# Routed experts in tiles of 256 rows: padding to 128, tiles of two halves, and transposing loads issued first

**Trace summary.** How to read it: one execution, slowest core, us unless ns; L and a number is a source line. 1 busy time by engine, 2 the same in 40 slices (tenths; PEclk the granted TensorE clock), 3 DMA queues, 4 the chain that set the end, 5 groups by cost and what they waited for, 6 DMA issues and landing times.

```text
span 653.8 us, 16850 instructions
## 1 busy us (share of the span) xinstructions
PE 537.5 (82%) x4865; PEld 387.6 (59%) x4865; DVE 437.1 (67%) x1067; ACT 340.1 (52%) x652; POOL 314.1 (48%) x282
## 2 busy tenths in 40 slices
PE   5939999997795559698969729999999399999991
PEld 3514344443333347486547618888888279898990
DVE  2976997544368986867586416777777067687780
ACT  4711132222674368175557526666676077676760
POOL 4435699100000330175527723767666436676774
PEclk9959999999797659699999959999999699999996
DMA  7940144703400000032238249999996256657740
GB/s 258 315 153 20 47 146 142 244 16 125 180 0 1 0 2 1 9 108 74 74 108 268 104 106 180 233 207 197 212 216 163 50 118 143 128 123 133 140 94 2
DMA packets 100340, 79.12 MB, mean 121 GB/s; under 512 B 49257, under 2 KB 90658, under 8 KB 100274
## 3 DMA queue, kind: packets, MB, share of 16 engines
q1 hardware_dynamic: 90962, 56.99, 34.7%
q0 software_dynamic: 9312, 21.26, 12.3%
HBM read 34.04 MB, written 36.72 MB: 108 GB/s over the span
## 4 chain that ended last, share of the span: by engine, by line
PE 52%; DVE 17%; issue 9%; POOL 8%; ACT 6%; DMA 4%; SPq 2%; ACTq 1%; POOLq 0%; DVEq 0%
PE bank L1187 12%; PE bank L1188 12%; PE bank L1189 12%; PE bank L1321 4%; PE bank L1261 4%; POOL first_rows L497 4%; PE bank L1231 3%; POOL result L514 2%; DVE st L885 2%; ACT region L616 2%; DVE st L747 1%; DMA region<-first_rows 1%; DVE region L728 1%; ACT region L668 1%; DVE store L790 1%
## 5 line engine op out<-in xcount | busy, mean ns | idle before, releaser
L1187 PE MATMUL bank<-region 128*128 (+3 forms) x1256 | 297.8, 260 | 45.7 <-DMA region<-first_rows 15.1
L1188 PE MATMUL bank<-region 128*128 (+3 forms) x1256 | 301.7, 260 | 0.0
L1189 PE MATMUL bank<-region 128*128 (+3 forms) x1256 | 300.8, 260 | 0.0
L668 ACT ACTIVATE region<-bank,vec 128x256 f32<-128x256 f32 x312 | 130.4, 472 | 102.8 <-PE bank L1189 77.3
L1187 PEld LDWEIGHTS bank<-region 128*128 128x128 f16 (+1 forms) x1256 | 123.7, 98 | 81.7 <-issue 55.4
L1133 DVE TENSOR_TENSOR region<-region 128x512 f16<-128x512 f32 x156 | 108.1, 693 | 85.5 <-ACT region L677 73.3
L1188 PEld LDWEIGHTS bank<-region 128*128 128x128 f16 (+1 forms) x1256 | 123.8, 99 | 29.3 <-issue 6.4
L1189 PEld LDWEIGHTS bank<-region 128*128 128x128 f16 (+1 forms) x1256 | 124.2, 99 | 27.8 <-issue 1.9
L505 POOL DMA_INDIRECT second_rows<-store x78 | 80.7, 1034 | 53.3 <-DVE store L1155 34.9
L514 POOL DMA_INDIRECT result<-store x78 | 81.3, 1043 | 49.2 <-DVE store L1155 28.7
L497 POOL DMA_INDIRECT first_rows<-store,idx x48 | 50.3, 1047 | 35.7 <-DVE store L1073 22.9
(11 more groups left out here) (190 smaller groups left out, 712.6 us busy)
## 6 DMA issues: line engine op xcount, KB each, us to landing
store<-first_rows SPq DMA_DIRECT2D x39, 260.0 KB, 3.9
store<-second_rows SPq DMA_DIRECT2D x39, 132.0 KB, 2.4
weights_cut<-wprep SPq DMA_DIRECT2D x9, 512.0 KB, 3.0
region<-weights_cut SPq DMA_DIRECT2D x1, 4608.0 KB, 14.3
region<-in_adj SPq DMA_DIRECT2D x8, 512.0 KB, 7.5
store<-in_x SPq DMA_DIRECT2D x8, 512.0 KB, 8.4
first_rows<-trash SPq DMA_DIRECT2D x15, 260.0 KB
second_rows<-trash SPq DMA_DIRECT2D x15, 260.0 KB
```

Source lines behind the costliest of these rows:

```text
L668: nc.scalar.activation(h32[:, 2 * T * u + c * TR:2 * T * u + (c + 1) * TR], bank[2 * u + c // 2][:, c % 2 * TR:(c % 2 + 1) * TR], ACT.Gelu ...
L1187: mm(o, lh, rh, start=start, stop=False)
L1188: mm(o, lh, rl, start=False, stop=False)
L1189: return mm(o, ll, rh, start=False, stop=stop)
```

**Timings so far.**

| What | Value |
|---|---|
| median of 3 runs | 654.34 us (653.28 to 655.59) |
| profiled execution | 655.5 us, its span 653.8 us |
| busy TensorE, VectorE, ScalarE, GpSimd | 537.5, 437.1, 340.1, 314.1 us |
| last scatter into the first table starts | 380.48 us |
| first product of routed part one, of part two | 389.45 us, 519.98 us |
| idle TensorE ahead of routed part two | 10.28 us, until the DMA of its rows |
| granted TensorE clock, 400 to 500 us | 1.00 of full speed |
| last GpSimd scatter into the result starts | 644.95 us |

**Task.**

```python
def _L0_ffn_ref(x, Wr, W1s, b1s, W2s, b2s, W1p, b1p, W2p, b2p):
    B, S, D, F, E, K = (8, 1024, 128, 512, 8, 2)
    gelu = lambda t: jax.nn.gelu(t, approximate=False)
    shared = gelu(x @ W1s + b1s) @ W2s + b2s
    rw = jax.nn.softmax(x @ Wr, axis=-1)
    topw, topi = jax.lax.top_k(rw, K)
    topw = topw / jnp.sum(topw, axis=-1, keepdims=True)
    mask = jnp.sum(jax.nn.one_hot(topi, E, dtype=topw.dtype) * topw[..., None], axis=-2)
    h = gelu(jnp.einsum('bsd,edf->bsef', x, W1p) + b1p)
    priv = jnp.einsum('bsef,efd->bsed', h, W2p) + b2p
    routed = jnp.einsum('bsed,bse->bsd', priv, mask)
    return shared + routed
```

**Change tried.** Rows of an expert are padded to 128 instead of 256. Each routed part has 36 tiles: 32 of one expert (256 rows each, as before), and four at the end that consist of two halves of 128 rows, each half with its own expert and place in the table. A tile of halves has two transposing and two plain loads, twice the number of products of half the width in the first layer, and eight GELUs instead of four. `make_tables` makes entries for 32 whole tiles and for 8 halves of each part. At the start of both parts the four transposing loads of the ring are issued ahead of the four plain loads. The diff, cut to its core (the rest carries the new numbering of tiles and entries to the other engines):

```diff
@@ -36,16 +36,19 @@
 HT = NT // HALVES
 TR = 256
 RB = TR // P
-TILES = (TOK + E * (TR - 1)) // TR
+WHOLES = TOK // TR
+MIXED = E // 2
+TILES = WHOLES + MIXED
+ENTRIES = WHOLES + 2 * MIXED
 PHASES = 2
 XGROUPS = ((0, 2), (2, 4), (4, 6), (6, BATCH))
-NR = PHASES * TILES
+NR = PHASES * ENTRIES
 RING4 = 4
 RING8 = 8
+GROUP = RING8
 WHOLE = 8
-GROUP = 6
 RCAP = TOK + TR
-SPARE = TILES - TOK // TR
+SPARE = MIXED
 TAIL = 4
 RW = 2 * D + TAIL
 YW = D + TAIL
@@ -271,6 +274,13 @@
         def four(ap):
             return ap.rearrange("p (j n) -> p j n", j=BT)

+        def parts_of(i):
+            return [i] if i < WHOLES else [WHOLES + 2 * (i - WHOLES) + j for j in range(RB)]
+
+        def landed(ring, ph, i):
+            before = sum(len(parts_of(n)) for n in range(i % ring, TILES, ring))
+            return 16 * (ph * before + sum(len(parts_of(n)) for n in range(i % ring, i + 1, ring)))
+
         def rows_of_tile(t):
             return pay[t * BT // PB].rearrange("p (b n) -> p b n", n=RW)[:, t * BT % PB:t * BT % PB + BT, :]

@@ -366,31 +376,45 @@
                 sp.reg_load(at, table[0:1, n:n + 1])
                 return sp.snap(at, min_val=0, max_val=E * RCAP + (SPARE - 1) * TR)

-            def rows_of(table, g, cols):
-                return table[ds(row_at(tile_row, g), TR), cols]
+            def rows_of(table, n, size, cols):
+                return table[ds(row_at(tile_row, n), size), cols]
+
+            def turn(table, ph, i):
+                u, parts = i % RING4, parts_of(i)
+                size = TR // len(parts)
+                turned_rows = xt_ring[u].rearrange("p (s n) -> p s n", s=2)
+                for j, n in enumerate(parts):
+                    sp.dma_start_transpose(turned_rows[:, :, j * size:(j + 1) * size],
+                                           rows_of(table, ph * ENTRIES + n, size, slice(0, D)).bitcast(f16)).then_inc(xt_loaded[u], 16)
+
+            def load(table, ph, i, rows, cols):
+                r, parts = i % RING8, parts_of(i)
+                out_rows = rows[r].rearrange("p (j n) -> p j n", j=RB)
+                for j, n in enumerate(parts):
+                    if len(parts) == 1:
+                        sp.dma_start(out_rows, rows_of(table, n + ph * ENTRIES, TR, cols).rearrange("(j p) n -> p j n", p=P)
+                                     ).then_inc(rows_loaded[r], 16)
+                    else:
+                        sp.dma_start(out_rows[:, j, :], rows_of(table, n + ph * ENTRIES, P, cols)).then_inc(rows_loaded[r], 16)
+
+            def turn_first(i):
+                if i >= RING4:
+                    sp.wait_ge(up_done, NSH + FC * (i - RING4 + 1))
+                turn(xs, 0, i)

             def load_first(i):
-                u, turn = i % RING4, i // RING4
-                if turn:
-                    sp.wait_ge(up_done, NSH + FC * (i - RING4 + 1))
-                sp.dma_start_transpose(xt_ring[u].rearrange("p (s n) -> p s n", s=2),
-                                       rows_of(xs, i, slice(0, D)).bitcast(f16)).then_inc(xt_loaded[u], 16)
-                r, turn = i % RING8, i // RING8
-                if turn:
-                    sp.wait_ge(passed_on[r], 16 * RB * turn)
-                sp.dma_start(rows_b[r].rearrange("p (j n) -> p j n", j=RB),
-                             rows_of(xs, i, slice(0, RW)).rearrange("(j p) n -> p j n", p=P)).then_inc(rows_loaded[r], 16)
+                if i >= RING8:
+                    sp.wait_ge(passed_on[i % RING8], 16 * RB * (i // RING8))
+                load(xs, 0, i, rows_b, slice(0, RW))
+
+            def turn_second(i):
+                sp.wait_ge(up_done, NSH + FC * (TILES if i < RING4 else TILES + i - RING4 + 1))
+                turn(xs2, 1, i)

             def load_second(i):
-                u, g = i % RING4, TILES + i
-                sp.wait_ge(up_done, NSH + FC * (TILES if i < RING4 else g - RING4 + 1))
-                sp.dma_start_transpose(xt_ring[u].rearrange("p (s n) -> p s n", s=2),
-                                       rows_of(xs2, g, slice(0, D)).bitcast(f16)).then_inc(xt_loaded[u], 16)
-                r, turn = i % RING8, i // RING8
-                if turn:
-                    sp.wait_ge(added[r], 16 * RB * turn)
-                sp.dma_start(y_rows[r].rearrange("p (j n) -> p j n", j=RB),
-                             rows_of(xs2, g, slice(D, RW)).rearrange("(j p) n -> p j n", p=P)).then_inc(rows_loaded[r], 16)
+                if i >= RING8:
+                    sp.wait_ge(added[i % RING8], 16 * RB * (i // RING8))
+                load(xs2, 1, i, y_rows, slice(D, RW))


             sp.wait_ge(tables, 1)
@@ -401,12 +425,20 @@
             for s in range(HALVES):
                 sp.wait_ge(dispatched[s], 16 * HB)
             for i in range(RING4):
+                turn_first(i)
+            for i in range(RING4):
                 load_first(i)
             for i in range(RING4, TILES):
+                turn_first(i)
                 load_first(i)
             for u in range(RING8):
                 sp.wait_ge(passed_on[u], 16 * RB * len(range(u, TILES, RING8)))
-            for i in range(TILES):
+            for i in range(RING4):
+                turn_second(i)
+            for i in range(RING4):
+                load_second(i)
+            for i in range(RING4, TILES):
+                turn_second(i)
                 load_second(i)
             for u in range(RING8):
                 sp.wait_ge(added[u], 16 * RB * len(range(u, TILES, RING8)))
@@ -658,17 +691,19 @@

             experts = Experts(act, RING8, 0)

-            def gelu_routed(ph, i, u, number, chunks):
-                e = experts.of(number)
+            def gelu_routed(ph, i, u, numbers, chunks):
                 g = ph * TILES + i
+                size = TR // len(numbers)
                 for c in chunks:
                     if c % 2 == 0:
                         act.wait_ge(up_done, NSH + FC * g + c + 2)
                         wait_alone(act, lo_done, LSH + FC * (g - 1) + c + 2, act_tick)
-                    nc.scalar.activation(h32[:, 2 * T * u + c * TR:2 * T * u + (c + 1) * TR],
-                                         bank[2 * u + c // 2][:, c % 2 * TR:(c % 2 + 1) * TR], ACT.Gelu,
-                                         bias=vec[:, ds(e * FC + VEC["b1p"][0] + c, 1)],
-                                         scale=1.0 / WSCALE).then_inc(gelu_done, 1)
+                    for j, number in enumerate(numbers):
+                        e = experts.of(number)
+                        ins = nc.scalar.activation(h32[:, 2 * T * u + c * TR + j * size:2 * T * u + c * TR + (j + 1) * size],
+                                                   bank[2 * u + c // 2][:, c % 2 * TR + j * size:c % 2 * TR + (j + 1) * size], ACT.Gelu,
+                                                   bias=vec[:, ds(e * FC + VEC["b1p"][0] + c, 1)], scale=1.0 / WSCALE)
+                    ins.then_inc(gelu_done, 1)

             def high_first(ph, i, u, r):
                 g = ph * TILES + i
@@ -676,30 +711,30 @@
                 wait_alone(act, down_done, NT + g - 1, act_tick)
                 nc.scalar.activation(hb_hi[r % RING4][:, 0:2 * TR], h32[:, 2 * T * u:2 * T * u + 2 * TR], ACT.Copy).then_inc(hi_a, 1)

-            def act_tile(ph, i, r):
-
-                gelu_routed(ph, i, r % 2, r, (0, 1))
-                gelu_routed(ph, i, r % 2, r, (2,))
+            def act_tile(ph, i, r, numbers):
+
+                gelu_routed(ph, i, r % 2, numbers, (0, 1))
+                gelu_routed(ph, i, r % 2, numbers, (2,))
                 high_first(ph, i, r % 2, r)
-                gelu_routed(ph, i, r % 2, r, (3,))
+                gelu_routed(ph, i, r % 2, numbers, (3,))
...
@@ -1025,37 +1060,64 @@
                     ins = nc.vector.tensor_copy(pv[:, :, AT].bitcast(i32), t2[:, k * PB:(k + 1) * PB])
                 ins.then_inc(route_ready, 1)

+            halves, left, at_end, ends_half, delta_half = (X[:, 2 * E * n:2 * E * (n + 1)] for n in range(5))
+            nine = X[:, 10 * E:12 * E + 2]
+
             def make_tables():


                 nc.vector.tensor_copy(trash_at[:, :], run_at[:, :])
                 link(tt(count_of[:, :], run_at[:, :], first_at[:, :], ALU.subtract))
-                sh = TR.bit_length() - 1
-                link(ts(small_i[:, :], count_of[:, :], float(TR - 1), None, ALU.add))
-                link(ts(small_i[:, :], small_i[:, :], sh, sh, ALU.logical_shift_right, ALU.logical_shift_left))
-                link(nc.vector.tensor_copy(padded[:, :], small_i[:, :]))
+                for rows_, size in ((padded, TR), (halves, P)):
+                    sh = size.bit_length() - 1
+                    link(ts(small_i[:, :], count_of[:, :], float(P - 1), None, ALU.add))
+                    link(ts(small_i[:, :], small_i[:, :], sh, sh, ALU.logical_shift_right, ALU.logical_shift_left))
+                    link(nc.vector.tensor_copy(rows_[:, :], small_i[:, :]))
```

(138 more changed lines are left out.)

**Outcome.** Change in run time: -0.37%.

Over 20 runs of each, the kernel went from 654.1 us (652.55 to 656.63) to 652.0 us (647.11 to 655.61). The ratio is 0.9963 with a 95% interval of 0.9945 to 0.9981, or 2.4 us less. The forecast was 646 us, some 8 us less. The time lies in the forecast range, 639.5 to 652.5 us, at its upper end; the direction holds, the size does not.

A forecast was written before the change was run, and what follows sets the result against it. Routed parts were taken as bound per tile, 2.76 us passed along TensorE, ScalarE and VectorE, whatever its rows. Terms -17.5 + 5.5 + 5 - 1.5 = -8.5 us gave 646 us, 8 times in 10 between 639.5 and 652.5.

The forecast's parts named there:

- the direction: Whole kernel: faster by over 0.3% at chance 0.87, within 0.3% at 0.06, slower at 0.07.
- the price of those tiles: Eight tiles of two halves in the routed parts: 0.6 us allowed for each, 5 us in all.
- the doubled work of SyncE's queue: Tiles of halves: queue work per tile doubles from 2.54 to at worst 5.1 us; the ring of four hides most.
- ScalarE's eight GELUs: Tiles of halves: ScalarE makes eight GELUs instead of four, within the 0.6 us allowed per tile.
- The tables: Table building on VectorE: 12 us instead of 6.5, moving the start of the routed part by the whole 5.5 us.
- Six tiles fewer: Routed parts: 39 tiles become 36 in each, saving 16.6 us at 2.76 us a tile, 17.5 with slower stretches.
- leading transposes: Start of both routed parts: transposing loads no longer wait behind plain loads, 1.5 us back.
- The strongest way to lose: Eight half tiles at the doubled issues' pace, 2.3 us extra each, 18.5 in all: about 659.5 us; slower: 0.07.

**Why the prediction was right in direction and wrong in size.**

**Main cause.** The change saves six tiles of 2.8 to 3.0 us and gives that back in the eight tiles of two halves: in the profiled runs the four steps of halves in each part took 20.60 and 17.78 us, the seven steps of whole tiles that they replace 20.63 and 19.84. With the halves' second transposing load and their split first layer taken out together, the kernel took 639.18 us, ratio 0.9798 to the kernel before, where the change has 0.9963: 10.8 us.

**The step that failed** is the price of those tiles: 0.6 us each, 5 us in all, allowed in the forecast. Their eight steps, each counted from one tile's second layer to the next, took 16.2 us more than whole tiles would (38.4 against 22.2), 2.0 us each. It went wrong twice.

- The forecast took the doubled work of SyncE's queue to be mostly hidden by the ring of four. A transposing load of 128 rows takes the queue as long as one of 256, some 1.2 us, so a tile of halves occupies it for 4.9 to 5.8 us in part two against 2.54 before. Four of them stand in a row at the end of each part. With the first layer back at whole products the ring covered the first of the four and no more: in part two the others waited 0.95, 1.81 and 2.67 us for their loads. With one transposing load for each such tile the kernel took 645.86 us, 4.4 us less than the change.
- The forecast did not price TensorE's queue at all. Half the width and twice the count looks like the same work: 24 products of 0.056 us against 12 of 0.109. But each group of three products works out two weight addresses from the expert's register. In whole tiles of the changed kernel it shows behind a fetch of experts (four groups 0.25 us apart, 599.76 to 600.57 us in the trace) and mostly not elsewhere; in tiles of halves three products start at 0.167 us and fall to 0.25 us within the tile. That products of 256 rows otherwise hide this work, and that the queue then has none left in hand, is read from this order, not shown by a run. With the experts of these tiles fixed when the program is built, and one transposing load, the ratio was 0.9802 (639.14 us) and these tiles stepped at 2.79 us in part two, against 0.9895 (645.86 us) and 3.3 to 5.7 us with experts from registers.

Because the two limits lie close together, taking away one shows little of the other: the load alone gave 4.4 us, the split first layer alone 0.9, both 10.8. The 0.9 is small for one more reason: in that run TensorE's granted clock fell to 0.50 with the waits for loads, which made the first layer of the last tile take 2.26 us in part one and 2.54 in part two, where 1.32 is the time at 1.00. In the change itself the clock fell so once, at the end of part one.

The second layer of these tiles pays for registers too. The last two steps of each part, with no first layer in them, took 5.44 and 5.27 us in the change, 4.39 and 3.55 before, and 3.90 in both parts with the experts fixed.

**The direction was in part luck.** The 29 steps of whole tiles ahead of the halves took 5.9 us less in both parts together than before (170.70 against 176.58), and no term of the forecast has this. The kernel before with its tables built twice shows the old time (176.84), the four variants of the changed kernel near the new one (170.8 to 172.7). In part two the slow steps come every eight tiles instead of every six; TensorE now fetches eight experts at once instead of six. That this is the cause was not tried alone. As the kernel gained only 2.4 us, it would likely have ended slower without those 4 to 6 us (an estimate from the traces).

**ScalarE's eight GELUs**, the first cost named in the forecast for these tiles, was not a limit in the change: ScalarE waits 1.1 to 2.3 us for TensorE ahead of them. With fixed experts it runs almost without a break, at 2.79 us a tile.

**The tables** were forecast at 12 us, 5.5 us more than before, moving the routed parts whole. They take 12.19 us, and GpSimd's wait behind them grew from 7.38 to 13.08 us; building the old tables twice, 6.46 us more of VectorE, made the kernel before 7.5 us slower (5.9 to 9.1). That bears the path out: VectorE, then the shared output, then scatters without a break.

**Six tiles fewer and leading transposes** were forecast at -17.5 and -1.5 us. With the tables' +5.5 that makes -13.5 us without the halves, and the kernel with one transposing load and a whole first layer measured 13.2 us less than before (11.6 to 14.8). The agreement is in part luck: the sum lacks the gain of the whole tiles, and that kernel still pays 3.5 us in its eight steps (25.7 against 22.2). The leading transposes shortened the start of part one by 1.19 us and that of part two by nothing: there the wait fell from 0.70 to 0.16 us, but TensorE ran 21 of the first two tiles' 24 products at a granted clock of 0.50 (1.2 GHz), where it had been 16.

**The end.** Of the slow tiles in part two some is regained: GpSimd's scatters ran behind in the kernel before, their last one starting 7.60 us after the last tile's second layer began (637.35 to 644.95), and 5.69 us after it now (634.27 to 639.96), as GpSimd catches up while TensorE is slow. With the experts fixed, and the tiles fast again, it is 7.7 us.

**The strongest way to lose**, tiles of halves at the pace of the doubled issues, is what came about in size: they cost 16.2 us more than whole tiles in the profiled run where that rival had 18.5. It named only the doubled issues, and TensorE's queue was as much of it. Its 659.5 us did not come, since the whole tiles and the end gave some back. It should have been the likely case.

**To carry to other kernels.**

When a tile is split, price each queue that issues its work, and not only the engine that does it: count the DMA issues, and the register-addressed operands, of the small tile, at the cost of one whatever its size. Where a few odd tiles stand in a row, a ring covers only the first ones; compare the queue's time for one tile with the pace, and not with the ring. When two limits lie close together, remove both before the cost of either is judged. When a sum comes out, still compare each term with its stretch of the trace: here a gain without a term stood against a cost that was too small.

**What the runs showed of the hardware.**

The queue's time for a transposing load does not fall from 256 rows to 128. The changed kernel's loads of part two, 32 of 256 rows and 8 of 128 rows under one line, lie between 1175 and 2057 ns with a median of 1197 ns, so no load of 128 rows took under 1175; plain loads have 378 ns at 256 rows and 338 ns at 128 (answer of the trace by tensor: ns, min/median/max).

```profile
L387 SPq DMA_TRANSPOSE region<-second_rows x40: 1175/1197/2057, 517.8 to 624.0; - x40
...
L395 SPq DMA_DIRECT2D store<-second_rows x32: 372/378/1812, 524.4 to 605.6; - x32
...
L398 SPq DMA_DIRECT2D store<-second_rows x8: 333/338/1074, 609.9 to 626.5; - x8
...
DMA to landing us min/median/max: 2.9/4.2/4.7
```

The Trainium skill, page "DMA: Bandwidth & Descriptors", section "Issuing engines are not separate DMA queues", calls the sequencer's time to initiate a DMA usually small relative to the DMA itself. Here a transposing load holds the queue for 1.2 us, and the transfers of this tensor take 2.9 to 4.7 us from issue to landing; in the tiles of halves SyncE's issues were one of the two limits, so this stream is not the usual case of that sentence.

At a granted clock of 1.00 TensorE ran a product of 128 columns with a weight load of its own every 0.056 us (0.167 us for three) when the experts were fixed, and in the changed kernel the first four groups of a tile of halves (617.01 to 617.51) went at that pace too. Later groups of that tile, whose two weight addresses come from registers, took 0.083 us a product (0.25 us for three). The Trainium skill, page "TensorE: Matmul & The Clock Gate", section "Back-to-back issue gap", gives about 81 ns for such pairs of weight load and product at 128 columns. The run with fixed experts shows 56 ns, so the weight load by itself does not cost that here; the register-addressed groups come out near the page's figure.

TensorE's granted clock fell to 0.50 (1.2 GHz) when waits for loads broke up its work: after a wait of 2.17 us at the end of part one in the changed kernel, and with one of 2.67 us at the end of part two when the first layer was whole. Products of 256 columns then came 0.21 us apart instead of 0.11.
